# A two-layer graph network kernel: constants early, b1 in the Gram product, new instruction orders, update gate last

### What does this kernel compute?

```python
h = relu(layernorm(x))
agg = epsilon * h + adj @ h
u = agg @ W1 + b1                                   # 128 -> 512
u = silu(u * rsqrt(mean(u * u) + 1e-6) * rms_weight)
x = x + u @ W2 + b2

h = relu(layernorm(x))
c = relu(bn1(conv1(h.T)))                           # 1 tap
x_conv = relu(bn2(conv2(c)) + h.T).T                # 17 taps
s = h @ w_se.T + b_se
A = exp(-dist(s)) * adj
x_nmp = A @ relu(h @ w_msg.T + b_msg)
gi = concat(x_conv, x_nmp) @ w_ih.T + b_ih
gh = h @ w_hh.T + b_hh
r, z = sigmoid(gi_r + gh_r), sigmoid(gi_z + gh_z)
n = tanh(gi_n + r * gh_n)
out = x + (1 - z) * n + z * h
```

### Which lines change?

On VectorE the two constant blocks of the distance operands are set in the beginning, after the pads, and the operands are one buffer for both groups instead of one each. b1 is stored as a 129th column of each block of W1 transposed, so that the Gram product yields W1 b1 too; the mean of b1 squared comes from one narrow product over squares that VectorE makes. b2's load moves behind the loads of w2 and layer 1, and b_msg's behind ih. In the last group it is the update gate z that is split into two halves and computed last, where it was the input part of n, and the final sum is written as 0.5·n + kept + 0.5·tanh_z·(h − n). The written orders of TensorE, ScalarE, VectorE and GpSimd are new, and with them the table of PSUM banks; ten warming products become eight. The diff, cut:

```diff
-FIRST_BANK = (3, 2, 5, 7)
+FIRST_BANK = (3, 5, 0, 1)
...
-WARM = 10
+WARM = 8
...
-        dist_l = sb("dist_l", [96, NG, T])
-        dist_r = sb("dist_r", [96, NG, T])
+        dist_l = sb("dist_l", [96, T])
+        dist_r = sb("dist_r", [96, T])
...
# TensorE
-                    last = nc.tensor.matmul(bank[GRAM_BANK][:, 0:P], raw("w1t", c), raw("w1t", c), start=c == 0, stop=c == HC - 1)
+                    last = nc.tensor.matmul(bank[GRAM_BANK][:, 0:P + 1], w1t_block(c, P), w1t_block(c, P + 1), start=c == 0, stop=c == HC - 1)
-            def bias_terms():
-                pe.wait_ge(vec_loaded, 16)
-                ps = bank[BIAS_BANK]
-                for c in range(HC):
-                    nc.tensor.matmul(ps[:, 0:1], raw("w1t", c), col(f"b1_{c}"), start=c == 0, stop=c == HC - 1)
-                for c in range(HC):
-                    last = nc.tensor.matmul(ps[:, 1:2], col(f"b1_{c}").to_broadcast([P, P]), col(f"b1_{c}"), start=c == 0,
-                                            stop=c == HC - 1)
-                last.then_inc(bias_terms_done, 1)
+            def bias_squares():
+                pe.wait_ge(const_ready, 1)
+                pe.wait_ge(b1_squares_ready, 1)
+                nc.tensor.matmul(bank[BIAS_BANK][:, 0:HC], mean_w[:].to_broadcast([P, P]), b1_squares[:], start=True, stop=True).then_inc(bias_squares_done, 1)
...
# TensorE, order: the front
+            bias_squares()
             gram_matrix()
             aggregate(0)
-            bias_terms()
             quadratic(0)
             w1(0, 0)
             w1(0, 1)
-            pe.wait_ge(gram_ready, 1)
             aggregate(1)
             mean_square(0)
             quadratic(1)
-            pe.wait_ge(bias_terms_ready, 1)
             w1(1, 0)
+            w1(1, 1)
+            rms_rows(0)
+            mean_square(1)
             aggregate(2)
-            mean_square(1)
-            rms_rows(0)
-            w1(1, 1)
-            quadratic(2)
             w1(0, 2)
             w1(0, 3)
+            quadratic(2)
             rms_rows(1)
+            aggregate(3)
+            pe.wait_ge(b1_mean_sq_ready, 1)
...
# TensorE, order: the end
-            r_of_xc(1)
-            z_of_xc(1)
-            pe.wait_ge(p1_ready, 2)
-            n_of_nmp(1)
-            pe.wait_ge(tanh_z_ready, 1)
-            n_of_nmp(2)
-            pe.wait_ge(conv_sum_ready, 2)
+            r_of_xc(1)
+            z_of_nmp(0)
+            n_of_xc(1)
+            z_of_xc(0)
+            pe.wait_ge(p1_ready, 2)
+            z_of_h2(1)
+            pe.wait_ge(tanh_r_ready, 1)
+            z_of_h2(2)
+            z_of_nmp(1)
+            z_of_nmp(2)
+            pe.wait_ge(gh_n_ready, 2)
             kept_by_features(2)
             kept_by_features(3)
-            n_of_xc(1)
-            n_of_xc(2)
+            z_of_xc(1)
+            z_of_xc(2)
...
# VectorE
-            def distance_constants():
-                nc.vector.memset(dist_l[64:96], -0.5)
-                nc.vector.memset(dist_r[32:64], -0.5).then_inc(dist_const_ready, 1)
...
             last.then_inc(pads_ready, 1)
+            nc.vector.memset(dist_l[64:96], -0.5)
+            nc.vector.memset(dist_r[32:64], -0.5).then_inc(dist_const_ready, 1)
 
             layernorm1(0)
             epsilon_identity()
+            bias_terms()
+            derived_vectors()
             layernorm1(1)
-            derived_vectors()
             aggregated(0)
+            gram_bias_of()
             layernorm1(2)
-            bias_terms()
             quadratic(0)
             layernorm1(3)
-            distance_constants()
             aggregated(1)
             mean_square_eps(0)
             quadratic(1)
+            mean_square_eps(1)
+            v_of(0, 0)
             aggregated(2)
-            mean_square_eps(1)
             split_low("layer1")
...
+            def h2_minus_n(g):
+                nc.vector.tensor_tensor(h_n[:, g], h2[:, g], tanh_r[:, g], ALU.subtract).then_inc(h_n_ready, 1)
+            def middle_of(g):
+                nc.vector.scalar_tensor_tensor(kept[:, g], tanh_r[:, g], 0.5, kept[:, g], ALU.mult, ALU.add).then_inc(middle_ready, 1)
+            def z_part(u):
+                nc.vector.scalar_tensor_tensor(tanh_z[:, g, cols], tanh_z[:, g, cols], 0.5, h_n[:, g, cols], ALU.mult,
+                                               ALU.mult).then_inc(z_part_ready, 1)
             def output(u):
-                nc.vector.scalar_tensor_tensor(tanh_r[:, g, cols], tanh_r[:, g, cols], -0.5, z_h[:, g, cols], ALU.mult,
-                                               ALU.add).then_inc(out_ready, 1)
+                nc.vector.tensor_tensor(tanh_z[:, g, cols], tanh_z[:, g, cols], kept[:, g, cols], ALU.add).then_inc(out_ready, 1)
...
# GpSimd, order
             layernorm1_scale(0)
+            adjacency_eps(0)
             batchnorm_scale()
-            adjacency_eps(0)
             adjacency_eps(1)
             layernorm1_scale(1)
             adjacency_eps(2)
             layernorm1_scale(2)
-            x_plus_b2(0)
-            x_plus_b2(1)
+            adjacency_eps(3)
             inverse_rms(0)
             layernorm1_scale(3)
-            adjacency_eps(3)
+            x_plus_b2(0)
             inverse_rms(1)
+            x_plus_b2(1)
```

More of the change, by code:

```diff
@@ L50 @@
 V_AT = {n: i for i, n in enumerate(V_NAMES)}
-FIRST_BANK = (3, 2, 5, 7)
-SECOND_BANK = (1, 0, 4, 6)
-KEPT_BANK = (3, 4)
+FIRST_BANK = (3, 5, 0, 1)
+SECOND_BANK = (2, 4, 6, 7)
+KEPT_BANK = (3, 2)
 SEED_BANK = (2, 2)
 MSG_BANK = (5, 3)
[L58 to L66, removed]
-WARM = 10
+DIST_BANK = (3, 6)
+NMP_BANK = (1, 7)
+P1_BANK = (5, 1)
+P0_P2_BANK = (4, 5)
+R_BANK = (0, 3)
+Z_BANK = (4, 1, 0)
+HN_BANK = (3, 2)
+IN_BANK = (6, 7)
+GRAM_BANK, BIAS_BANK = 1, 0
+WARM = 8
 UNITS = [(0, slice(0, T)), (1, slice(0, PT)), (1, slice(PT, T))]
@@ L92, in build @@
         warm_x = sb("warm_x", [P, T], F32R)
-        gram = sb("gram", [P, P])
+        gram = sb("gram", [P, P + 1])
+        b1_squares = sb("b1_squares", [P, HC])
         gram_bias = sb("gram_bias", [P, 1])
         mean_sq_bias = sb("mean_sq_bias", [P, 1])
+        b1_mean_sq = sb("b1_mean_sq", [P, 1])
         bn_var = sb("bn_var", [P, 2])
@@ L204, in build @@
         tanh_z_ready, tanh_r_ready = sem("tanh_z_ready"), sem("tanh_r_ready")
-        z_h_ready, base_ready, r_gh_ready = sem("z_h_ready"), sem("base_ready"), sem("r_gh_ready")
-        n_in_ready, n_ready, z_n_ready, out_ready, stored = (
-            sem(n) for n in ("n_in_ready", "n_ready", "z_n_ready", "out_ready", "stored"))
+        h_n_ready, middle_ready, r_gh_ready, z_part_ready = sem("h_n_ready"), sem("middle_ready"), sem("r_gh_ready"), sem("z_part_ready")
+        n_in_ready, n_ready, out_ready, stored = (sem(n) for n in ("n_in_ready", "n_ready", "out_ready", "stored"))
         def need(eng, semaphore, count):
@@ L338, in weights_split, with w1t_block @@
                 pe.wait_ge(lo_ready[lot], pieces)
+            def w1t_block(c, n):
+                at = W_AT["w1t"] + c * (P + 1)
+                return w_raw[:, at:at + n]
             def gram_matrix():
@@ L442, in distances @@
                 for j in range(PER):
-                    last = nc.tensor.matmul(bank[DIST_BANK[g]][:, graph(j)], dist_l[:, g, graph(j)], dist_r[:, g, graph(j)],
+                    last = nc.tensor.matmul(bank[DIST_BANK[g]][:, graph(j)], dist_l[:, graph(j)], dist_r[:, graph(j)],
                                             start=True, stop=True)
@@ L493, in conv2_p2_tap, with gate_of_h2 @@
                 half_conv_tap(conv2_p2(g), g, PH, 2, sum_taps, nth, conv2_done)
-            def gate_of_h2(ps, block_, g, last):
+            WHOLE = slice(0, T)
+            def gate_of_h2(ps, block_, g, cols, last):
                 weights_split("layer1")
@@ L498, in gate_of_h2, with z_of_h2 @@
                 pe.wait_ge(h2_lo_ready, 2 * g + 2)
-                return exact(ps, "hh", block_, h2_hi[:, g], h2_lo[:, g], True, last)
+                return exact(ps, "hh", block_, h2_hi[:, g, cols], h2_lo[:, g, cols], True, last)
             def r_of_h2(g):
-                gate_of_h2(bank[R_BANK[g]][:], 0, g, False)
-            def z_of_h2(g):
-                gate_of_h2(bank[Z_BANK[g]][:], 1, g, False)
+                gate_of_h2(bank[R_BANK[g]][:], 0, g, WHOLE, False)
+            def z_of_h2(u):
+                gate_of_h2(z_ps(u), 1, *UNITS[u], False)
             def n_of_h2(g):
-                gate_of_h2(bank[HN_BANK[g]][:], 2, g, True).then_inc(hn_done, 1)
+                gate_of_h2(bank[HN_BANK[g]][:], 2, g, WHOLE, True).then_inc(hn_done, 1)
             def gate_of_nmp(ps, block_, g, cols, first):
@@ L516, in r_of_nmp, with z_of_nmp, n_of_nmp @@
             def r_of_nmp(g):
[L517 to L523, removed]
+                gate_of_nmp(bank[R_BANK[g]][:], 3, g, WHOLE, False)
+            def z_of_nmp(u):
+                gate_of_nmp(z_ps(u), 4, *UNITS[u], False)
+            def n_of_nmp(g):
```

(265 more changed lines are left out.)

150 lines of the change are left out of this document (59 added, 91 removed).

### What does the profiler show before the change?

One profiled execution on the slowest core, in us unless ns is written; L12 is line 12 of the kernel. 1 busy time (PEld: TensorE's weight loads), 2 busy tenths in 40 slices (PEclk: granted clock), 3 DMA queues, 4 the chain that ended last, 5 costly groups with the idle time before them and its releaser, 6 DMA issues.

```text
span 85.2 us, 1553 instructions; the slowest of 8 cores (82.6 to 85.2 us)
## 1 busy us (share of the span) xinstructions
PE 74.5 (87%) x482; PEld 67.1 (79%) x482; DVE 55.5 (65%) x164; ACT 44.7 (52%) x88; POOL 21.7 (25%) x39
## 2 busy tenths in 40 slices
PE   2999990599999998899999999999999999999700
PEld 2749980498877986789899999999999998888600
DVE  4236987446899999999956305392008628997990
ACT  4213331306399937799998972694002530683630
POOL 3065766557450054504001300060000330000000
PEclk9999999555999999999999999999999999999995
DMA  0889999950000000000000000000000000000303
GB/s 8 162 167 238 245 175 290 309 216 13 0 0 8 0 0 0 0 4 0 0 8 0 0 4 0 0 8 0 0 0 0 4 8 0 0 0 0 123 0 123
DMA packets 3032, 4.50 MB, mean 53 GB/s; under 512 B 464, under 2 KB 2000, under 8 KB 3024
## 3 DMA queue, kind: packets, MB, share of 16 engines
q1 hardware_dynamic: 2880, 4.39, 19.4%
q10 hardware_dynamic: 144, 0.01, 0.1%
HBM read 3.88 MB, written 0.52 MB: 52 GB/s over the span
## 4 chain that ended last, share of the span: by engine, by line
PE 54%; DVE 7%; issue 3%; ACT 1%; DVEq 1%; ACTq 0%
PE bank L322 13%; PE bank L326 13%; PE bank L323 13%; PE bank L398 4%; PE bank L436 2%; PE bank L443 2%; PE bank L451 2%; PE bank L406 2%; DVE v L976 2%; DVE w_lo L922 1%; DVE w_raw L930 1%; PE bank L412 1%; ACT h_nodes L738 1%; ACT v L732 1%; DVE x L982 0%
## 5 line engine op out<-in xcount | busy, mean ns | idle before, releaser
L322 PE MATMUL bank<-c_hi,w_hi 128*128 128x248 f32 (+3 forms) x52 | 15.4, 296 | 0.0
L326 PE MATMUL bank<-c_lo,w_hi 128*128 128x248 f32 (+3 forms) x52 | 14.7, 283 | 0.0
L323 PE MATMUL bank<-c_hi,w_lo 128*128 128x248 f32 (+3 forms) x52 | 14.7, 283 | 0.0
L323 PEld LDWEIGHTS bank<-c_hi,w_lo 128*128 128x128 f32 x52 | 9.8, 189 | 0.2
L322 PEld LDWEIGHTS bank<-c_hi,w_hi 128*128 128x128 f32 x52 | 9.8, 189 | 0.2
L1215 POOL TENSOR_TENSOR rstd<-var,minus_half 128x2 f32<-128x2 f32 x8 | 5.9, 742 | 15.5 <-DVE var L945 11.9
L326 PEld LDWEIGHTS bank<-c_lo,w_hi 128*128 128x128 f32 x52 | 9.8, 189 | 0.0
L389 PE MATMUL bank<-agg,w_raw 128*128 128x256 f32 x32 | 9.3, 416 | 0.1
L732 ACT ACTIVATE v<-v,vec 128x256 f32<-128x256 f32 x16 | 7.4, 502 | 1.9 <-DVE v L976 1.9
L398 PE MATMUL bank<-w_raw,v 128*128 128x128 f32 x64 | 8.4, 276 | 0.0
L398 PEld LDWEIGHTS bank<-w_raw,v 128*128 128x128 f32 x64 | 7.9, 191 | 0.1
(11 more groups left out here) (125 smaller groups left out, 178.8 us busy)
## 6 DMA issues: line engine op xcount, KB each, us to landing
w_raw<-weights SPq DMA_DIRECT2D x2, 544.0 KB, 11.2
w_raw<-weights SPq DMA_DIRECT2D x3, 256.0 KB, 6.0
w_raw<-weights SPq DMA_DIRECT2D x2, 384.0 KB, 9.4
x_in<-x_nodes SPq DMA_DIRECT2D x4, 128.0 KB, 5.5
adj_in<-adj_t SPq DMA_DIRECT2D x4, 128.0 KB, 5.7
out<-tanh_r SPq DMA_DIRECT2D x1, 256.0 KB, 2.0
out<-tanh_r SPq DMA_DIRECT2D x2, 128.0 KB, 1.7
b_sb<-b SPq DMA_DIRECT2D x1, 64.0 KB, 7.9
```

The source lines that it names most:

```text
L322: nc.tensor.matmul(out_ps, part(w_hi, name, block_), hi, start=first, stop=False)
L323: nc.tensor.matmul(out_ps, part(w_lo, name, block_), hi, start=False, stop=False)
L326: return nc.tensor.matmul(out_ps, part(w_hi, name, block_), lo, start=False, stop=last)
```

### How fast was the old version?

| | |
|---|---|
| timed runs | median 89.96 us of 3 (87.89 to 89.98) |
| profiled execution, own time | 87.01 us |
| profiled execution, span of cores | 82.6 to 85.2 us |
| TensorE busy on the slowest core | 74.5 us (87%) |
| VectorE, ScalarE, GpSimd busy | 55.5, 44.7, 21.7 us |
| granted TensorE clock, cores | 0.944 to 0.994 |

### What was predicted before the run?

TensorE was taken to bound the kernel from about 37 us, with front losses shifting everything behind. 2.1 + 1.3 + 0.5 = 3.9 us gave 86.1 from the median 89.96, 84.0 from the fastest 87.89; forecast 85.0, range 82.6 to 87.6.

### What happened to the run time?

The edit saved 3.5% of the run time.

The changed kernel takes 85.92 us in the median of 4 runs (84.72 to 87.34), against 88.92 us of the kernel before in 4 runs beside it. The ratio is 0.965, 95% interval 0.961 to 0.969: faster. The ratio rests on two runs of each kernel: 87.84 and 87.89 us before, 84.72 and 84.79 after. The kernel before took 87.01 us in its own profile and 85.77 to 87.29 us in 18 undisturbed runs on three other chips, so those two are high for it and the true gain may be nearer 2.3 us than 3.1 (an estimate, 87.01 less 84.75).

The account below looks back on a forecast made before the run.

Parts of the forecast that it names:

- The copy: In the front stages, VectorE's copy of the second aggregate, freed of the two constants ahead of it, runs about 2.1 us earlier.
- The clock: With TensorE's idle stretch under one us, half of the 2.6 us between cores 0 and 6 comes back: 1.3 us.
- strongest counter-case: Between 20 and 45 us new orders make TensorE wait at lowered clock, giving back 3.9 us: 89.5 us; within 2%: 0.12.
- The end: After TensorE's last product, with the update gate last, one VectorE half (0.38 us) and a hand-over go: about 0.5 us less.
- the new order of taps and gates: The changed order of taps and gates was credited with nothing in the forecast sum.

### Why was the prediction right on the total, and where its steps missed?

**The main cause.** Two constant blocks on VectorE, 0.91 us each, stood between the third pair's moments and the copy of the second aggregate, and TensorE stood 3.17 us for that copy. Moving only these blocks (at half their size) into VectorE's first wait took the kernel before to a ratio of 0.970 (0.964 to 0.975), and the whole change reached 0.965 (0.961 to 0.969) beside its own runs of the kernel before. The changed kernel with only the blocks put back took 1.017 (1.009 to 1.025) of the time before. The gain is made by the constants; the b1 column, the orders, the loads and the gate at the end together are not shown to add to it, and without the early constants they cost.

**The copy, forecast 2.1 us earlier.** Right in mechanism and nearly in size. The copy came 2.04 us earlier on a core at full clock in the changed kernel and 2.37 us earlier with the constants alone; there the last product started 2.42 us earlier too, so nothing of it was waited away.

**The clock, of which half of 2.6 us was to come back.** The prediction took the 2.6 us between its fastest and its slowest core as the price of the lowered clock and expected half of it back. In the kernel before, seven of eight cores fell to half clock from 14 to 17 us on, behind the stand, for 3.4 or 6.8 us. With the constants alone none did before TensorE's end, and yet the cores still lay 2.1 us apart (80.2 to 82.3). The slowest core gained 2.9 us (85.2 to 82.3) where the fastest gained 2.4 (82.6 to 80.2), so about 0.5 us came on top, not 1.3: the slowest core then waited for other things (2.5 us for an inverse root, while GpSimd waited 2.0 us for b2).

In the whole change the clock fell again near 30 us on six of eight cores, behind new stands of 0.36 and 0.66 us and among narrow products. This cost 1.0 to 1.4 us on each core that lost it. Four filler products in those stands removed that fall on every core, with the ratio at 0.968 (0.961 to 0.975). So the forecast fall was removed and another came, which the prediction had only as its strongest counter-case. Nor was the first kind of fall gone for good: with the new end beside the early constants two of eight cores ran at half clock in parts of 10 to 19 us, and in the profile of the whole change six of eight did, though no core in the two runs that its ratio counts has a mean clock as low as those that recorded it there (0.907 to 0.909). What decides that is open.

The Trainium skill, "TensorE: Matmul & The Clock Gate", section "What's actually happening", says that the array's clock is cut in two according to how busy TensorE has been. The rows agree: the granted clock is 1.0 or 0.5, and a 256-column fp32 product takes 379 ns at one and 634 ns at the other.

**The end, forecast at 0.5 us.** It did not come where the new end was tried without the other orders. In the changed kernel the way from the start of TensorE's last product to the end of VectorE's last row did shrink, from 2.75 to 2.32 us. But VectorE sets the end there: from h minus n on it works back to back for 3.24 us (75.49 to 78.73). With the new end set beside the early constants, the other orders as before, this chain takes the same 3.23 us (75.45 to 78.68), and the way came out at 3.22 us because TensorE was done 0.95 us earlier; the ratio was 0.977 (0.972 to 0.982), no better than the constants alone. The number 0.43 us, close to the forecast, is luck. The reasoning counted the operations behind the last product and left out the full-width ones that VectorE still had to finish.

**The step that failed: the new order of taps and gates was credited with nothing.** It costs. With the constants put back in their old place, all other parts together made the kernel 1.7% slower than before. With the constants early, the fastest core at full clock spans 80.2 us with the constants alone and 81.1 us with the whole change, and TensorE's last product starts 1.23 us later (76.41 against 75.18). The new end is a part of that: alone beside the early constants it made TensorE's way from the first transposes of h2 (the second layer's h) to its last product 0.6 us longer (46.3 us against 45.7).

A stand of 1.11 us ahead of the first gather is new too and was on every core: the distances end at 42.4 us, ScalarE then makes one cast and loads the table for the exponential (1.28 us, from 43.39), the masked matrix is ready at 46.0, and the new order has too few products in between. But it is not the price. Moving three taps ahead of the gather took the stand away and shortened the same way by only 0.1 us (48.3 to 48.2), as smaller waits came behind it; the kernel's ratio was 0.986 (0.978 to 0.994). Which part of the new orders costs the rest stays open.

The Trainium skill, "ScalarE: Activation LUTs", section "What ACT_TABLE_LOAD costs", gives about 1283 ns for the load; the trace agrees with 1.28 us.

**The sum.** 3.9 us were forecast and 3.1 us measured, from 87.84 and 87.89 to 84.72 and 84.79 us in undisturbed runs. Those two runs before are high: the kernel before took 87.01 us in its profile and at most 87.29 in 18 undisturbed runs elsewhere, and from 87.01 the gain is 2.3 us. The slowest cores say the same (85.2 us in the profile before, 82.9 and 83.0 in the two runs after). The fastest cores at full clock gained 1.5 us (82.6 to 81.1), made of 2.4 us from the constants and 0.9 us lost to the rest. That the total came out inside the range is in part luck: the constants gave a little more than was said, the clock and the end less, and the orders, priced at nothing, took some back. The forecast of 85.0 us was also a choice between 86.1, reckoned from the median of 89.96, and 84.0, reckoned from the fastest run.

### What carries over to other kernels?

When one engine stands for a copy, look at what its producer does just before that copy in program order; work with no inputs, such as constants, belongs into that producer's first wait. When a change bundles such a move with new orders, time the move by itself: here it was the whole gain, and everything else, without it, made the kernel 1.7% slower. Before filling a new stand on TensorE, ask what waits come next: here the removal of a 1.11 us stand gave back 0.1 us. Give a reordered TensorE a second look for stands well under a microsecond among narrow products: here 1.0 us of them was followed by a fall of the clock that cost a core 1.0 to 1.4 us more. And do not read the end of a kernel off the distance to TensorE's last product alone; look at whether another engine works back to back there.

### What did the hardware show that was not expected?

- Two stands of 0.36 and 0.66 us with sparse small products round them were followed by half clock on 18 of 32 core records (the changed kernel and three made from it); the stand of 0.7 to 0.8 us before the same transposes, with the old order round it, on none of 24 (the kernel before and two made from it). What else decides which cores lose it is open.
- The record of the granted clock can be silent. Core 7 of the changed kernel shows 1.00 in every stretch up to 30 us, that from 14 to 16 us above included. Yet four of its 256-column products there take 1.91 us, and the same four on core 1 take 1.03 us (core 7 first, then core 1):

```profile
15.05 1.91 PE L391 MATMUL bank<-agg,w_raw 128*128 128x256 f32 x4
13.79 1.03 PE L391 MATMUL bank<-agg,w_raw 128*128 128x256 f32 x4
```

  Single products of this kind take 634 ns on core 7 in that time, where 379 is usual. The durations are the better witness there. Core 5 with its 1.000 is another such core. The Trainium skill, "TensorE: Matmul & The Clock Gate", section "Seeing it yourself", warns that the clock's trace events have been unreliable; this core agrees.
